# Softmax weights left in PSUM by the transpose and read there; four sum tiles in two PSUM banks

## The diff under test

The transpose of the exponentials goes to bank 4 or 5 by turns of scans and stays there: `weight` is now a view of those two banks, and ScalarE's copy to SBUF is gone. VectorE (`weigh`) and ScalarE (`columns`) read the weights in PSUM; ScalarE's `columns` of a quad now waits for VectorE's `weighed` of it, and `weigh` for the `columns` of the quad before. The sums of four tiles, which had the banks 2 to 5, lie two to a bank in the banks 2 and 3; TensorE waits for the adds of a bank's pair, and an add waits for both matmuls of the pair. In ScalarE's list `columns(b)` moves behind `make_hot(b + 1)`, `enter` and `weights_of`.

```diff
-        weight = sb("weight", [P, 2, P // HEADS, HEADS])
...
+        weight = [ps[4 + k][:, 0:P].rearrange("p (h g) -> p g h", h=HEADS) for k in range(2)]
...
             def row_max(c):
...
-                at_least(v, sm["turned_w"], c)
+                at_least(v, sm["weights"], c)
...
             def weigh(i):
...
                 v.wait_ge(sm["weights"], c + 1)
                 at_least(v, a0["summed"], QUAD * (i - 1))
+                at_least(v, a0["wcol"], i)
...
-                                weight[:, c % 2, j * QUAD:(j + 1) * QUAD, :].unsqueeze(3).to_broadcast([P, QUAD, HEADS, HDIM]),
+                                weight[c % 2][:, j * QUAD:(j + 1) * QUAD, :].unsqueeze(3).to_broadcast([P, QUAD, HEADS, HDIM]),
...
             def add0(t):
-                v.wait_ge(a0["summed"], t + 1)
+                v.wait_ge(a0["summed"], t // 2 * 2 + 2)
...
-                v.tensor_tensor(to, to, ps[2 + t % QUAD][:, 0:ACCW].rearrange("p (a f) -> p a f", a=1), ALU.add).then_inc(a0["added"], 1)
+                o = t % 2 * ACCW
+                v.tensor_tensor(to, to, ps[2 + t // 2 % 2][:, o:o + ACCW].rearrange("p (a f) -> p a f", a=1), ALU.add).then_inc(a0["added"], 1)
...
             def columns(i):
...
                 at_least(a, a0["summed"], QUAD * (i - 1))
-                a.activation(vw[:, i % 2, :, F:F + HEADS], weight[:, c % 2, j * QUAD:(j + 1) * QUAD, :],
+                a.wait_ge(a0["weighed"], i + 1)
+                a.activation(vw[:, i % 2, :, F:F + HEADS], weight[c % 2][:, j * QUAD:(j + 1) * QUAD, :],
                              ACT.Copy).then_inc(a0["wcol"], 1)
...
             def weights_of(c):
                 a.wait_ge(dve_step, mark[f"below{c}"])
                 a.activation(run[:], below[:], ACT.Exp).then_inc(sm["exp"], 1)
-                a.wait_ge(sm["turned_w"], c + 1)
-                at_least(a, a0["weighed"], SCAN * (c - 1))
-                at_least(a, a0["wcol"], SCAN * (c - 1))
-                a.activation(weight[:, c % 2].rearrange("p g h -> p h g"),
-                             ps[7][:, 0:P].rearrange("p (h g) -> p h g", h=HEADS), ACT.Copy).then_inc(sm["weights"], 1)
...
             for s in range(QUADS + LAG):
                 b, c, step = s - LAG, s // SCAN - 1, s % SCAN
-                if 0 <= b < QUADS:
-                    a.wait_ge(sm["weights"], b // SCAN + 1)
-                    columns(b)
                 if 0 < b < QUADS and b % SCAN == 0:
                     factor_of(b // SCAN)
                 if 0 <= b + 1 < QUADS:
                     make_hot(b + 1)
                 if step == 0 and 0 <= c < SCANS:
                     enter(c)
-                    split(c)
                 if step == 1 and 0 <= c < SCANS:
                     weights_of(c)
+                if 0 <= b < QUADS:
+                    a.wait_ge(sm["weights"], b // SCAN + 1)
+                    columns(b)
+                if step == 0 and 0 <= c < SCANS:
+                    split(c)
...
             def turn_row(c):
                 t.wait_ge(dve_step, mark[f"row{c}"])
-                at_least(t, sm["weights"], c)
+                at_least(t, sm["entered"], 2 * c)
...
             def turn_weights(c):
                 t.wait_ge(sm["exp"], c + 1)
-                t.transpose(ps[7][:, 0:P], run[:], ident[:]).then_inc(sm["turned_w"], 1)
+                at_least(t, a0["weighed"], SCAN * (c - 1))
+                at_least(t, a0["wcol"], SCAN * (c - 1))
+                t.transpose(ps[4 + c % 2][:, 0:P], run[:], ident[:]).then_inc(sm["weights"], 1)
...
             def value(i):
...
                 for j in range(QUAD):
-                    at_least(t, a0["added"], i * QUAD + j - QUAD + 1)
-                    t.matmul(ps[2 + j][:, 0:ACCW], hot0[:, i % 2, j, :], vw[:, i % 2, j, :], start=True, stop=True).then_inc(a0["summed"], 1)
+                    if j % 2 == 0:
+                        at_least(t, a0["added"], i * QUAD + j - QUAD + 2)
+                    t.matmul(ps[2 + j // 2][:, j % 2 * ACCW:(j % 2 + 1) * ACCW], hot0[:, i % 2, j, :], vw[:, i % 2, j, :], start=True, stop=True).then_inc(a0["summed"], 1)
```

More of the change, by code:

```diff
@@ L316, in graph_layers @@
         sm = dict(turned=sem("sm_turned"), row=sem("sm_row"), entered=sem("sm_entered"), split=sem("sm_split"), back=sem("sm_back"),
-                  exp=sem("sm_exp"), turned_w=sem("sm_turned_w"), weights=sem("sm_weights"), drop=sem("sm_drop"),
+                  exp=sem("sm_exp"), weights=sem("sm_weights"), drop=sem("sm_drop"),
                   factor=sem("sm_factor"))
```

## The computation

```python
q = (feature @ Wq.T).reshape(N, H, D)      # k and v likewise
scores = jnp.einsum('ehd,ehd->eh', q[src], k[dst]) * D ** (-0.5)
mx = jax.ops.segment_max(scores, dst, num_segments=N)
ex = jnp.exp(scores - mx[dst])
den = jax.ops.segment_sum(ex, dst, num_segments=N)
a = ex / den[dst]
msg = v[src] * a[:, :, None]
ft = jax.ops.segment_sum(msg, dst, num_segments=N)
rst = (ft.reshape(N, H * D) @ Wscale.T).reshape(N, H, IN)
return rst.sum(axis=1) + feature
...
h = jnp.maximum(_layernorm(x, axis=-1), 0.0)
x = x + _L0_gnn_ref(h, ...)                # then L1, L2 and L3 in the same way
```

## The kernel as it stood

| what | value |
|---|---|
| time, median of 3 runs | 4586.98 us (4586.92 to 4591.31) |
| profiled execution: its own time; its span | 4593.09 us; 4591.3 us |
| busy share of the span: TensorE matmul, VectorE, ScalarE, GpSimd | 64%, 52%, 31%, 69% |
| 900 to 1100 us: busy VectorE, ScalarE, GpSimd of 200 us | 146.99, 88.35, 152.91 us |
| 900 to 1100 us: granted TensorE clock | 0.74 |

### Its profile

One profiled execution on the slowest core, in us unless ns is written; L12 is line 12 of the kernel. 1 busy time (PEld: TensorE's weight loads), 2 busy tenths in 40 slices (PEclk: granted clock), 3 DMA queues, 4 the chain that ended last, 5 costly groups with the idle time before them and its releaser, 6 DMA issues.

```text
span 4591.3 us, 69252 instructions
## 1 busy us (share of the span) xinstructions
PE 2932.5 (64%) x9820; PEld 2053.5 (45%) x9820; DVE 2404.7 (52%) x7764; ACT 1444.4 (31%) x4416; POOL 3168.7 (69%) x3355
## 2 busy tenths in 40 slices
PE   5566666666636666666677666666668666666665
PEld 4466656566523444444444444444434344444344
DVE  5577777777654444444375444444446444444444
ACT  3244444444422222222264222222223222222221
POOL 3777777777457777777633777777772677777775
PEclk8677777777655555555587555555558655555555
DMA  4555555555232222222224222222224322222222
GB/s 131 158 158 156 154 155 155 155 154 157 65 61 53 53 53 53 53 53 53 49 96 154 53 53 53 53 53 53 53 52 167 101 53 53 53 53 52 53 53 68
DMA packets 201889, 396.54 MB, mean 86 GB/s; under 512 B 60150, under 2 KB 97294, under 8 KB 201742
## 3 DMA queue, kind: packets, MB, share of 16 engines
q0 software_dynamic: 115568, 264.75, 23.1%
q1 hardware_dynamic: 77570, 126.44, 8.7%
q10 hardware_dynamic: 8604, 3.79, 0.3%
HBM read 327.24 MB, written 67.50 MB: 86 GB/s over the span
## 4 chain that ended last, share of the span: by engine, by line
PE 30%; DMA 29%; issue 15%; POOL 12%; DVE 10%; DVEq 3%; ACT 1%; SPq 0%; ACTq 0%; POOLq 0%
DMA ring<-t_d,row_of 25%; PE ps L1290 18%; POOL ring L845 7%; POOL arena L860 4%; DVE SUMS L641 3%; PE ps L1188 3%; DMA arena<-qv_d,src_of 3%; PE ps L1229 2%; PE ps L1317 2%; PE ps L1318 2%; DVE SUMS L589 2%; DVEq L581 1%; PE ps L1255 1%; DVEq L641 1%; DVE vw L570 0%
## 5 line engine op out<-in xcount | busy, mean ns | idle before, releaser
L845 POOL DMA_INDIRECT ring<-t_d,row_of x2352 | 2221.2, 944 | 867.1 <-issue 380.2
L1290 PE MATMUL ps<-ring,onehot 128*128 128x128 f32 (+1 forms) x4704 | 1853.9, 497 | 1145.9 <-DVE SUMS L641 584.7
L1290 PEld LDWEIGHTS ps<-ring,onehot 128*128 128x128 f32 x4704 | 1178.2, 311 | 1822.6 <-DVE SUMS L641 974.9
L1034 ACT ACTIVATE arena<-ring 128x128 f32 (+1 forms) x2352 | 730.3, 310 | 2251.3 <-DMA ring<-t_d,row_of 2249.7
L641 DVE TENSOR_TENSOR SUMS<-SUMS,ps 128x128 f32 (+1 forms) x2352 | 679.5, 289 | 1339.5 <-PE ps L1290 1336.9
L860 POOL DMA_INDIRECT arena<-qv_d,src_of x832 | 816.0, 981 | 257.7 <-issue 221.5
L474 DVE TENSOR_SCALAR onehot<-iota_row,col 128x128 f32<-128x128 f32 x2352 | 748.3, 319 | 350.5 <-PE ps L1290 342.0
L1188 PE MATMUL ps<-big,ring 128*128 x1664 | 353.1, 379 | 269.3 <-DVE ring L510 268.3
L1188 PEld LDWEIGHTS ps<-big,ring 128*128 128x128 f32 x1664 | 306.2, 276 | 302.9 <-issue 302.1
L1229 PE MATMUL ps<-vw,onehot 128*128 128x133 f32 x1664 | 348.7, 374 | 69.4 <-DVE SUMS L589 65.1
L962 ACT ACTIVATE onehot<-iota_row,rel_of 128x128 f32<-128x128 f32 x832 | 264.5, 389 | 375.3 <-PE ps L1229 375.3
(11 more groups left out here) (202 smaller groups left out, 1459.6 us busy)
## 6 DMA issues: line engine op xcount, KB each, us to landing
shared<-rel_d SPq DMA_DIRECT2D x208, 256.0 KB, 3.6
t_d<-arena SPq DMA_DIRECT2D x98, 512.0 KB, 2.6
ring<-t_d,row_of POOLq DMA_INDIRECT x2352, 2.5
arena<-qv_d,src_of POOLq DMA_INDIRECT x832
qv_d<-arena SPq DMA_DIRECT2D x49, 128.0 KB, 1.7
X<-in_x ACTq DMA_DIRECT2D x4, 768.0 KB
t_d<-arena SPq DMA_DIRECT2D x3, 838.5 KB, 14.9
own<-own_d SPq DMA_DIRECT2D x104, 16.2 KB
```

The source lines that it names most:

```text
L845: g.indirect_dma_start(ring[:, k, 0:width], None, table, bass.IndirectOffsetOnAxis(ap=row_of[:, kind, s:s + 1], axis=0)).then_inc(q["rows" ...
L1034: a.activation(where[:, bass.ds(at, 1), 0:width], ring[:, k, 0:width].rearrange("p (a f) -> p a f", a=1), ACT.Copy).then_inc(done, 1)
L1290: t.matmul(ps[k][:, 0:width], onehot[:, k, :], ring[:, k, 0:width], start=True, stop=True).then_inc(g["summed"], 1)
```

## On the chip

Run time stayed within half a per cent, down by 0.18%.

The changed kernel takes 4579.53 us, median of 12 runs (4576.45 to 4582.18), against 4587.68 us for the kernel before in as many runs: ratio 0.9982, 95% interval 0.9975 to 0.999. That is 8 us less, where 17 us more were forecast.

The account below looks back on a forecast made before the run. GpSimd was taken to bound the attention while gathers run. 4587 + 17 (drain) + 3 (gathers held up) - 3 (last scan's copy and transpose chain, overlap) = 4604 us, range 4586 to 4636.

Parts of the forecast that it names:

- The gain: Attention while gathers run: removing the weight copy, off GpSimd's path, was forecast to return nothing.
- The loss: Drain after the gathers end, near 1190 us: the new series of steps adds about 17 us over ten quads.
- 4.05: Changed kernel's quad in series: 1.66 + 1.27 + 0.72 + 0.21 us plus handoffs estimated at 0.2, about 4.05 us.
- 2.3: Old quad in the drain: bound by ScalarE (2.2 us) or three of four matmuls, an add and a weigh, about 2.3 us.
- ten quads: After the last gather: about ten quads drain with GpSimd idle, each paying the longer series, about 17 us together.
- 3 us for gathers held up: While gathers run: a scan comes near GpSimd's 41 us and may now and then hold gathers up, 3 us allowed.
- The strongest way to the other side: Drain already near 4 us a quad, so the chain hides and time stays 4588 us; within 0.2% had chance 0.28.

## Looking back

### Why the prediction was wrong

The forecast was 4604 us, 17 us slower; measured was 8 us faster. Two terms, of opposite sign, make up the result.

**The gain, which the forecast set at zero.** It said that GpSimd bounds the attention while it gathers (right: its idle gaps are 0.30 us a gather before and after, 252 us in all both times, and none over 0.35), and that the removed weight copy, off that path, therefore "returns nothing there". For the copy itself that holds: the run that had the copy back, with `weigh` (VectorE's multiply of the gathered rows by the weights) reading PSUM, kept the gain. The step that failed is that nothing else of the change was priced for this stretch: it took the time of one gather as fixed and asked only what work of other engines went away. But a gather's own time depended on what VectorE was running. Before the change `weigh` multiplied two inputs from SBUF for 0.68 us a quad, and a gather that began in it ended later by nearly all that was left of it: it took 1.30 us where 0.45 to 0.55 us were left, 0.95 us where next to nothing was. With the weights read from PSUM every gather that begins in a `weigh` takes 0.95 us. The mean gather fell from 982 to 962 ns, the 832 gathers' stretch became 15.5 us shorter, and since GpSimd bounds it, all of that counted.

This is shown, not only argued. With `weigh` alone put back to an SBUF copy the gathers took 982 ns again, and the kernel was 0.17% slower than the one before (4606.35 against 4598.8 us). With `weigh` out of PSUM and ScalarE's columns, copy and order as before, the gathers stayed at 963 ns and the kernel was 0.33% faster than before (4584.05 us). The paired banks were in both runs, so they are not what shortens the gathers.

The hint was in the profile: gathers with a mean of 982 ns, of which 670 of 832 took 0.94 or 0.95 us in the timeline and 139 over 1.00, up to 1.35. A mean above the usual value of a group that sets the pace asks what the long ones have in common.

**The loss, forecast at 17 us and measured at 7.3.** The forecast saw that with `columns(b)` (ScalarE's step that puts the weights into four columns) behind `make_hot(b+1)` (its one-hot for the next quad) a quad goes sums, one-hot, columns, sums in series, and that this shows only once the gathers have ended. That is right. One turn in the drain of the changed kernel, in the timeline (TensorE, ScalarE and two of VectorE's steps):

```profile
1212.84 2.11 PE L1232 MATMUL ps<-vw,onehot 128*128 128x133 f32 x8 [2.24 <-ACT vw L975]
1214.21 0.29 DVE L592 TENSOR_TENSOR SUMS<-SUMS,ps 128x133 f32 x1 [2.25 <-PE ps L1232]
...
1214.99 1.28 ACT L965 ACTIVATE onehot<-iota_row,rel_of 128x128 f32<-128x128 f32 x4 [2.25 <-PE ps L1232]
...
1215.79 0.68 DVE L572 TENSOR_TENSOR vw<-arena,ps 128x512 f32<-128x512 f32 x1
1216.30 0.72 ACT L968 ACTIVATE onehot<-onehot,ones 128x512 f32<-128x512 f32 x1
...
1216.93 0.17 ACT L975 ACTIVATE vw<-ps 128x16 f32<-128x16 f32 x1
...
1217.20 2.11 PE L1232 MATMUL ps<-vw,onehot 128*128 128x133 f32 x8 [2.24 <-ACT vw L975]
```

Sums to sums 4.36 us, where the forecast had 4.05. In the kernel before:

```profile
1219.12 2.11 PE L1229 MATMUL ps<-vw,onehot 128*128 128x133 f32 x8 [3.23 <-DVE SUMS L589]
1220.05 0.29 DVE L589 TENSOR_TENSOR SUMS<-SUMS,ps 128x133 f32 x1 [0.98 <-PE ps L1229]
1220.56 0.29 DVE L589 TENSOR_TENSOR SUMS<-SUMS,ps 128x133 f32 x1 [0.21 <-PE ps L1229]
1221.06 0.29 DVE L589 TENSOR_TENSOR SUMS<-SUMS,ps 128x133 f32 x1 [0.21 <-DVE SUMS L589]
1221.27 0.69 DVE L570 TENSOR_TENSOR vw<-arena,weight 128x512 f32<-128x512 f32 x1
...
1222.21 1.67 PE L1229 MATMUL ps<-vw,onehot 128*128 128x133 f32 x6 [0.98 <-DVE SUMS L589]
```

Here it is 3.09 us, where the forecast had 2.3: three of four matmuls, an add and a `weigh`. It took the matmuls of a quad at their mean over the busy stretch, 1.66 us, so three of four at 1.24; in the drain the four take 2.11, and the third add begins 1.94 us after the sums. `weigh` follows that add by 0.21 us and the next sums follow `weigh` by 0.94. TensorE's granted clock was 0.73 from 300 to 1150 us and 0.50, the lower of its two levels (1.2 GHz), from 1216 to 1240 (the number before the last two):

```profile
300.00:1150.00 850.00, 572.16 (x2896) 512.91 (x2897) 625.26 (x1656) 384.21 (x1117) 648.58 (x662) 0.73 0.57 156
1216.00:1240.00 24.00, 14.55 (x56) 12.83 (x56) 12.47 (x37) 13.86 (x37) 0.00 (x0) 0.50 0.00 0
```

So a quad lost 1.27 us instead of 1.75. And it is not ten quads, which is the other half of the mis-sized term. From the last gather to the first add of the last eight quads it takes 26.05 us before (1190.91 to 1216.96) and 25.79 after (1175.80 to 1201.59): in this half of the drain, which holds the last quad's products and the maxima and factor of the last scan, the series costs nothing that shows in the total. The first adds of the last eight quads then spread over 29.6 us after and 22.1 before, 1.1 us for each of seven steps, 7.6 us, which is the whole loss.

Two tiles sharing a bank (an add waits for both matmuls of its pair) put the first add 1.37 us after the sums (1212.84 to 1214.21) in place of 0.93. With ScalarE's columns, copy and order as before, a turn took 3.53 us, the same 0.44 longer than before. In the changed kernel this wait adds nothing more, because `weigh` is done at 1216.47 us and the one-hot only at 1217.02: sums, one-hot and columns make up the 4.36 us by themselves.

**While the gathers run.** The forecast allowed 3 us for gathers held up by the longer chain near the end of a scan. There were none: the longer chain took up slack of VectorE, whose waits ahead of its products fell from 244 to 176 us over the attention, and the gathers' gaps didn't grow (252.3 us in all before, 251.8 after).

**The strongest way to the other side** that the forecast named was a drain already so slow, through the last scan's maxima and the lower clock, that the chain hides in it. The first half of the drain was like that, and at the lower clock the old turn did take longer than the forecast had it (3.09 us for 2.3). But the second half grew all the same, and the gain came from the gathers, for which the forecast had no term.

### What to carry to other kernels

Where GpSimd's indirect DMAs set the pace, ask of each VectorE operation that runs beside them whether it reads two inputs from SBUF: moving one of them to PSUM shortened the gathers by 2% (982 to 962 ns) at nearly the same VectorE time (683 to 678 ns), and it was worth nothing as soon as something else set the pace (4701.76 and 4702.99 us in the two kernels with one more multiply a quad). It isn't the only question to ask: the one-hot comparison reads one tensor and held gathers too. Look at the spread of the rows that bound a stage, not only at their mean. And when a reordering puts engines in series, price both the old and the new turn by rows from the stretch where it counts, since means from a busier stretch, at a granted clock of 0.73, gave 2.3 us for a turn that took 3.09 at 0.50. Ask also for how many turns the series lasts: it was seven and not ten.

### What the runs showed of the hardware

- A gather that begins in a VectorE multiply of two SBUF inputs ends later by about what is left of that multiply less 0.13 us: 1.115, 1.218 and 1.298 us for 0.25 to 0.35, 0.35 to 0.45 and 0.45 to 0.55 us left, against 0.95 undisturbed. In kernels with one more such multiply a quad, the one with both inputs in SBUF did the same (1.110, 1.210 and 1.294 us) and the one with an input in PSUM did not (0.947, 0.946 and 0.948). VectorE's multiply isn't slowed: `weigh` took 683 ns before and 678 after.
- Not every operation of VectorE does this. Gathers that began in the adds to SUMS, one input of which is in PSUM, took 0.948 us on average in both kernels (187 and 156 of them), and those that began in the reduction to scores 0.948 and 0.947 us.
- Two inputs from SBUF are not the only case. Gathers that began in the one-hot comparison of 512 columns, which reads one tensor and one value a partition, took 1.028 us on average before and 1.046 after (56 and 75 of them). Here VectorE can wait as well: the comparison, 0.48 us as a rule, took 0.65 to 0.73 us each of the 14 times before that it began 0.45 to 0.55 us after a gather did. Why it behaves otherwise than the multiply wasn't tested.
- What is left after the change, 13.5 us over 832 gathers, lies mostly with gathers that began in this comparison (7.3 us; 4.4 before) and in the two-input scans of the maxima, such as the second one of the turns (3.4 us; up to 1.39 us for a gather). That these could be taken away as well wasn't tried.
